# A perceiver layer in float32: two products of TensorE written with 128 weight rows instead of 64

**Profile.** One profiled execution on the slowest core, in us unless ns is written; L12 is line 12 of the kernel. 1 busy time (PEld: TensorE's weight loads), 2 busy tenths in 40 slices (PEclk: granted clock), 3 DMA queues, 4 the chain that ended last, 5 costly groups with the idle time before them and its releaser, 6 DMA issues. The chain is left out here.

```text
span 339.6 us, 5563 instructions; the slowest of 8 cores (328.8 to 339.6 us)
## 1 busy us (share of the span) xinstructions
PE 289.3 (85%) x1922; PEld 254.5 (75%) x1922; DVE 212.2 (62%) x446; ACT 174.1 (51%) x514; POOL 169.7 (50%) x186
## 2 busy tenths in 40 slices
PE   4687959988986996776767699999998799999995
PEld 4476848876765695565556699999998689998994
DVE  1678795797897356997996444444433436665662
ACT  3265754566564167776504135555543365665531
POOL 2187876678678021356455547666551143333332
PEclk9959995999999578585656599999999999999999
DMA  6995821320152011000000020433224225452000
GB/s 166 268 331 162 215 69 65 85 62 6 59 185 64 1 64 45 17 2 0 0 0 4 0 64 0 125 108 96 93 95 133 101 71 162 140 145 90 2 0 33
DMA packets 11644, 28.25 MB, mean 83 GB/s; under 512 B 2368, under 2 KB 4672, under 8 KB 11456
## 3 DMA queue, kind: packets, MB, share of 16 engines
q1 hardware_dynamic: 10848, 26.16, 25.0%
q0 software_dynamic: 624, 1.67, 2.7%
q10 hardware_dynamic: 144, 0.07, 0.1%
HBM read 28.41 MB, written 0.26 MB: 84 GB/s over the span
## 5 line engine op out<-in xcount | busy, mean ns | idle before, releaser
L110 ACT ACTIVATE w_high<-w_raw 128x1024 fp32r<-128x1024 f32 (+1 forms) x53 | 50.1, 952 | 28.0 <-DMA w_raw<-w_attn_dram 13.9
L115 POOL TENSOR_TENSOR w_low<-w_raw,w_high 128x1024 fp32r<-128x1024 f32 (+1 forms) x23 | 51.3, 2232 | 15.6 <-ACT w_high L110 15.1
L1540 POOL TENSOR_TENSOR me_HH<-me_hw,me_HH 128x256 fp32r<-128x256 f32 x25 | 22.1, 884 | 46.1 <-ACT me_HH L1443 46.1
L115 DVE TENSOR_TENSOR w_low<-w_raw,w_high 128x768 fp32r<-128x768 f32 (+1 forms) x30 | 32.8, 1096 | 4.1 <-ACT w_high L110 4.1
L126 PE MATMUL sa_J<-sa_HT,w_high 128*128 128x256 f32 x128 | 26.0, 301 | 4.2 <-DVE sa_HT L1233 4.2
L126 PE MATMUL xa_J<-w_high,xa_XT 128*128 128x512 f32 (+1 forms) x64 | 22.5, 403 | 4.8 <-ACT xa_sq L398 3.2
L672 POOL TENSOR_TENSOR xa_t<-xa_t 128x512 f32<-128x512 f32 x8 | 15.6, 1948 | 20.5 <-DVE xa_t L521 20.5
L126 PE MATMUL me_ACC<-w_high,me_HH 128*128 128x256 f32 x100 | 24.7, 309 | 0.1
L552 DVE TENSOR_SCALAR xa_PR<-xa_PR,xa_rinv 128x192 f32<-128x192 f32 x32 | 23.9, 788 | 0.6
L126 PEld LDWEIGHTS sa_J<-sa_HT,w_high 128*128 128x128 f32 x128 | 20.7, 199 | 4.3 <-DVE sa_HT L1233 4.3
L1508 DVE TENSOR_TENSOR me_hw<-me_C,me_hu 128x256 f32<-128x256 f32 x22 | 9.3, 425 | 23.3 <-PE me_C L1569 23.3
(11 more groups left out here) (240 smaller groups left out, 919.3 us busy)
## 6 DMA issues: line engine op xcount, KB each, us to landing
w_raw<-w_attn_dram SPq DMA_DIRECT2D x28, 512.0 KB, 5.1
w_raw<-w_moe_dram SPq DMA_DIRECT2D x25, 384.0 KB, 3.2
sel_bc<-sel_bc_dram POOLq DMA_DIRECT2D x1, 768.0 KB, 9.1
sel_e<-sel_e_dram POOLq DMA_DIRECT2D x1, 704.0 KB, 6.3
xa_ctx_raw<-ctxT_dram SPq DMA_DIRECT2D x2, 256.0 KB, 9.1
X<-x_dram SPq DMA_DIRECT2D x2, 128.0 KB, 7.7
out_dram<-X SPq DMA_DIRECT2D x1, 256.0 KB, 2.2
w_x<-xproj_dram SPq DMA_DIRECT2D x1, 160.0 KB, 12.9
```

The lines of the kernel that those rows point to most:

```text
L110: act.activation(self.part(HI, j), self.raw(j), ACT.Copy).then_inc(self.rounded, 1)
L115: engine.tensor_tensor(self.part(LO, j), self.raw(j), self.part(HI, j), ALU.subtract).then_inc(self.ready(j)[0], 1)
L1540: pool.tensor_tensor(HH[i % 2][:, LO], hw[i % 2][:], HH[i % 2][:, HI], ALU.subtract).then_inc(hh_full, 1)
```

**Starting point.**

| what | value |
|---|---|
| time, median of 3 runs | 339.66 us |
| span of the profiled execution, slowest core (core 5) | 339.6 us |
| all cores, spans | 328.8 to 339.6 us |
| mean granted clock, slowest and fastest core | 0.887, 0.930 |
| busy: PE, DVE, ACT, POOL | 85%, 62%, 51%, 50% |
| cross-attention, 64 to 94 us: PE, DVE busy | 27.02 and 24.05 of 30 us |
| routed units, 279 to 337 us: PE, DVE, ACT busy | 57.16, 33.54, 29.02 of 58 us |
| granted clock in these two stretches | 1.00 and 1.00 |
| own-key value products, spread products (instructions) | 32, 22 |

**Task.**

```python
def cross_attention(x, ctx):            # per batch row: 64 tokens, 128 context keys
    k_full = concat([k_ctx, k], axis=keys)      # 128 context keys, then 64 own keys
    v_full = concat([v_ctx, v], axis=keys)
    probs = softmax(q @ k_full.T * scale + mask)
    return (probs @ v_full) @ wo                # 16 heads of 128 in 4 key/value groups

def moe(t):                             # 16 experts of 176 rows, 6 of them used per token
    cw = scatter(topv / sum(topv), topi)        # tokens x experts, the gate weights
    hh = silu(t @ eg_w.T) * (t @ eu_w.T)
    routed = einsum('eti,edi,te->td', hh, ed_w, cw)
    return routed + silu(t @ sg_w.T) * (t @ su_w.T) @ sd_w.T
```

**Change tried.** The own values of a step go into two tiles of 128 rows, one per batch row, whose other 64 rows are zeroed once; the gate weights and the 0/1 table get 128 rows, of which only the 64 used ones are not zero (the table's lower half repeats a pattern against zeroed weights).

```diff
-        VS = [sb(f"VS{j}", [P, HD]) for j in range(3)]
+        VS = [sb(f"VS{j}", [P, 2, HD]) for j in range(3)]
...
-                dve.tensor_copy(VS[s % 3][:], J[bank][:, HD:2 * HD]).then_inc(J_dve[bank], 1)
+                for b in range(2):
+                    own = slice(b * LEN, (b + 1) * LEN)
+                    last = dve.tensor_copy(VS[s % 3][own, b, :], J[bank][own, HD:2 * HD])
+                last.then_inc(J_dve[bank], 1)
...
+            def clear_other_batch():
+
+                for buf in VS:
+                    dve.memset(buf[LEN:2 * LEN, 0, :], 0.0)
+                    dve.memset(buf[0:LEN, 1, :], 0.0)
+
+            clear_other_batch()
             moments(0)
...
                 pe.matmul(PO[:, b, :], VC[s % 3][:, b, :], PT[b][:, 0, :], start=True, stop=False)
-                own = slice(b * LEN, (b + 1) * LEN)
-                if b == 1:
-                    pe.wait_ge(pv_done[0], s + 1)
-                pe.matmul(PO[:, b, :], VS[s % 3][own, :], PT[b][own, 1, :], start=False, stop=True).then_inc(pv_done[b], 1)
+                pe.matmul(PO[:, b, :], VS[s % 3][:, b, :], PT[b][:, 1, :], start=False, stop=True).then_inc(pv_done[b], 1)
...
-        cw, CWS = sb("cw", [P, NT, 32]), sb("CWS", [64, TOKENS], F32R)
+        cw, CWS = sb("cw", [P, NT, 32]), sb("CWS", [P, TOKENS], F32R)
...
             pool.memset(prob[:, :, EXPERTS:], 2.0)
+            pool.memset(CWS[:].bitcast(F32), 0.0)
             pool.memset(cw[:, :, EXPERTS:], 0.0).then_inc(cw_set, 1)
...
-    row = np.arange(64)
+    row = np.arange(P)
...
-        "sel_e": ((row % 32)[:, None, None] == np.arange(ROWS).reshape(1, ROUTED, P) // INNER).astype(np.float32),
+        "sel_e": ((row % 32 + row // 64 * 32)[:, None, None] == np.arange(ROWS).reshape(1, ROUTED, P) // INNER).astype(np.float32),
...
-            "sel_bc": sb("sel_bc", [BC_PARTS * 2 * DSTATE, 2 * DSTATE, P], BF16), "sel_e": sb("sel_e", [64, ROUTED, P], F32R),
+            "sel_bc": sb("sel_bc", [BC_PARTS * 2 * DSTATE, 2 * DSTATE, P], BF16), "sel_e": sb("sel_e", [P, ROUTED, P], F32R),
```

**Predicted.** The prediction took TensorE to bound both changed places; 6.2 us from the spread products plus 2.3 us from cross-attention (4.5 less 2.2 for copies) made 8.5 us, 331.2 us; it predicted 331.5 us, range 328 to 336.5.

**After the run.** Change in run time: -4.1%.

The changed kernel takes 326.43 us (median of 4 runs, 324.24 to 328.03) against 339.62 us: a ratio of 0.959, 95% interval 0.9543 to 0.9638.

The account below looks back on a forecast made before the run.

Parts of the forecast that it names:

- TensorE is the limit in the routed units, and their gain lies wholly on the path: Routed units: TensorE busy 57.16 of 58 us, each spread product's consumer has slack, so all 6.2 us saved count.
- A 64-row product costs 0.28 us in two gaps: Routed units: changes between 128 and 64 rows cost 0.09 + 0.19 us per spread product; 22 x 0.28 = 6.2 us gained.
- the forecast gain of 8.5 us: Whole kernel: 6.2 us from the spread products plus 2.3 us from cross-attention, giving 331.2 us.
- The copies of the values add up to 2.2 us on the path: Cross-attention: the own-value copy becomes two, adding up to 0.28 us in each of 8 steps, 2.2 us at most.
- The value products give 4.5 us, 2.3 with the copies: Cross-attention: 0.28 us for each of 16 uses, 4.5 us; 2.3 us remain after the copies, perhaps 1 to 3.
- The clearing and the larger table cost nothing: Clearings precede x's arrival and a wait for mean squares; the table's extra 704 KB loads while queues are little used.
- The clock stands at nothing in the sum, and if it acts it takes the gain away: Whole kernel: denser TensorE work is granted less clock, eating all the gain, some 342 us; chance of slower 0.05.
- the other side: Whole kernel: the change makes it slower instead of faster, some 342 us; chance 0.05.
- ratio of clock to time, 10 us for 0.04: Across cores: slowest has 0.887 and 339.6 us, fastest 0.930 and 328.8, so 0.04 of clock costs over 10 us.

**Why the time fell further than predicted.**

The main cause is that products of 64 weight rows stood alone among products of 128, and each change of the row count cost TensorE 0.19 us. The change takes away 2 x 22 such changes of row count in the expert stage, which are worth 8.0 us between the first and the last spread product (54.0 to 46.0 us on every core; with only that product changed the kernel took 8.2 us less), and 2 x 16 in the cross-attention, where the change of the value products alone took 6.7 us off. Only some 2.5 of these 6.7 us are steps that run faster at full clock. Most of the rest goes with the granted clock: the slowest cores took 14 to 14.7 us for the last step interval of the cross-attention, in good part at the lower level of the clock, and take 10.2 to 10.7 us now. Why they were granted more is open.

**TensorE is the limit in the routed units, and their gain lies wholly on the path: right.** All that the spread product lost showed in the time. The Trainium skill, in "TensorEngine Tiling (Array Packing)", section Key Properties, says that changing the tiling mode drains TensorE. If a product of 64 rows among products of 128 counts as another mode, the time by that rule is lost at the changes and not in each 64-row product, and the trace agrees: a second 64-row product right behind the first cost 0.12 us, what a 128-row one costs, and the pair paid 0.38 us for its two changes, as one product did.

**A 64-row product costs 0.28 us in two gaps: wrong, and this is the step that failed first.** The prediction read how late the 64-row product starts and how late the one behind it does (0.09 and 0.19 us), and stopped. The product after that was late too, by 0.10 us. With three gaps the price is 0.38 us and the term is 22 x 0.38 = 8.4 instead of 6.2 us; measured are 8.0 to 8.2. That accounts for 2 of the 4.7 us by which the forecast gain of 8.5 us fell short of the measured 13.2.

**The copies of the values add up to 2.2 us on the path: wrong.** With the copy split and nothing else, steps last what they did to 0.08 us. The kernel took 1.0 us more, with an interval of -0.1 to 1.9 us, but the stage with the copies is as long as before (90.4 and 90.5 us in the mean of the cores). In these steps VectorE does not set the pace. Its scaling of the probabilities ends with a 2.4 us subtraction of GpSimd, and GpSimd's chain starts at the rotation, ahead of the copies. A copy on an engine that later has to wait for another is paid out of the wait. VectorE was recorded busy for 24 of 30 us there, but not all of that is work: in five of the eight steps two scalings take 3.1 to 3.2 us, where they take 0.55 undisturbed, and 2.6 us of them are this standstill. That there is a limit was shown by doubling the copies: 2.2 us more in all, of which 0.9 are a step in which the granted clock fell on five of the eight cores.

**The value products give 4.5 us, 2.3 with the copies: wrong as a size of 6.7 us, and close at full clock by two errors.** At 0.38 us two products would give 0.76 us a step, 0.56 at the price predicted. At full clock a step became 0.34 to 0.5 us shorter. The traces of the steps at full clock show why it is less than 0.76. From the first value product to the last one TensorE gains 0.4 us: 0.2 at the first 64-row product (the transposes behind it still start 0.1 us late, for a reason that no run shows) and 0.2 at the change into the second. The change back to 128 rows behind the last value product, another 0.19 us, comes after the product that releases the output copy. VectorE's rotation follows that copy, starts 0.46 us earlier than before, and the step ends 0.47 us earlier. The six intervals ahead of the last give 2.5 us, near the 2.3 of the prediction, which took too much for the products (0.56 a step) and took off 2.2 us for copies that cost nothing. The stage fell by 3.9 us in the mean of the cores: the last interval adds to those steps, as it fell from 12.2 to 10.4 us in that mean, and that goes with the clock (below).

**The clearing and the larger table cost nothing: held.** From the start of the expert stage's warm-up to the first spread product it is 15.2 us in both kernels. The first probabilities come at 32.2 us instead of 30.9 in the mean of the cores. That start varies between executions by as much without any clearing of the values as with it: they came at 31.3, 31.4 and 31.6 us in three kernels without it, and at 31.0 and 31.6 us in two others with it. The dropped wait of batch row 1 on batch row 0 had cost nothing either: in the kernel before the own-key product follows the context product by 0.53 us with it and without it.

**The clock stands at nothing in the sum, and if it acts it takes the gain away: wrong, and by the traces this is the larger part of the miss.** The prediction named the clock only as a way to the other side: TensorE denser in work would be granted less of it. Between 95 and 125 us the slowest cores of the kernel before were granted 0.77 to 0.83 of the clock, a third to a half of the time at the lower level of 1.2 GHz, and their last step interval was 14 to 14.7 us instead of the 9.6 of the two cores with full clock. With the value products at 128 rows all cores had 0.94 there and 10.2 to 10.7 us: the worst case is gone, and so is the best. As the time is that of the slowest core, this adds to the gain: in the profiled executions the mean of the cores fell by 10.9 us and the slowest by 13.8. It belongs to the value products, since in four kernels that keep them at 64 rows, the one with only the spread product changed among them, the cores are spread from 0.77 to 1.00. Why the clock comes out so is not settled. What was seen is that TensorE stands idle for 1.5 to 3 us in most steps ahead of the turning of the probabilities, that the cores became alike when the steps were 3 to 4% shorter, and that steps made longer by doubled copies had more of the low clock again (0.89 on five cores), with 128 rows and all. The prediction's ratio of clock to time, 10 us for 0.04, compared whole spans and was no help in telling the direction.

The sum is then 8.2 and 6.7 us for the two parts, 14.9 against 13.2 us measured for both, within the 1.6 us to either side that each part has.

**What to carry to other kernels.**

Where a few products use fewer weight rows than their neighbours, padding them with zeroes to the full count can be a gain, as what cost time here was the change and not the rows; or put such products side by side, so that many share two changes. When a gap is priced from a timeline, read on until the starts have their regular spacing again. Before added work on an engine is put on the path, look whether an instruction behind it lasts far longer than its twins: that is a wait, and it pays first. And where the time is that of the slowest core, look at the granted clock of every core in the stage that is changed: here one step took 9.6 us on some cores and 14.7 on another.

**What the runs showed of the hardware.**

A change between 128 and 64 weight rows cost TensorE 0.19 us at full clock, in two halves around the first product behind it. The duration of that product in the records grows as well, from 0.28 to 0.38 us, while the 64-row product behind another one has 0.28.

VectorE's scaling from and to on-chip memory stood still while GpSimd subtracted a weight piece of 1,024 columns: two scalings took 2.5 to 3.2 us beside it and 0.55 without, and VectorE was recorded busy all the while. GpSimd's subtraction took 2.4 us in every kernel. The Trainium skill, in "GPSIMD Engine Reference", section Architecture, says that GpSimd's one read and one write port are shared with VectorE. The trace agrees in that VectorE is held while GpSimd works; it does not show which port does it.
